# The experts of a mixture layer: dense over all tokens, and in three passes over sorted rows

## What was changed

`expert_layer` goes, and three parts take its place:

- `route_layer` does what `prepare` and `combine` did, for chunks c, c - 1 and c - 2 in one stage, and ranks the tokens of every expert (matmuls with a triangular matrix and with ones give the running counts). Each token's normalised row of 256 numbers is written twice to DRAM (`x_sorted`) by indirect DMAs of 128 rows from GpSimd, into the segments of its two experts. At the end a table says for each of 72 tiles at which row it starts and which expert it has. The residual stays in SBUF (`base`).
- `expert_tiles` runs 72 tiles of 256 rows: load, transpose, first layer, GELU, second layer, bias, store to `y_sorted`. The expert's number comes from the table into a register of each engine.
- `gather_outputs` fetches two rows for each token by indirect DMAs and sums them, with `base`, by matmuls with diagonal matrices that hold the shares.

The loops that were hardware loops over pairs of chunks are written out. The semaphores of the first two parts are handled in another way (`cleanup_on_exit`).

The diff, cut; the body of `expert_layer` goes as a whole:

```diff
-def expert_layer(nc, sems, ctx, x1, att, w, scale_col, own_bias, gates, out):
...
+ROWS = 2 * P
+SEG_TILES = B * L // ROWS
+SEG = B * L + ROWS
+TILES = 2 * B * L // ROWS + E_
...
+def route_layer(nc, sems, ctx, x1, att, w, scale_col, own_bias, weights, base, share, place, tile_at, x_sorted):
...
+            load_inputs(0)
+            load_inputs(1)
+            for dst, src in weights:
+                sp.dma_start(dst, src).then_inc(big_loaded, 16)
+            sp.wait_ge(set_up, 1)
+            for n in range(E_):
+                sp.dma_start(x_sorted[E_ * SEG + n * ROWS:E_ * SEG + (n + 1) * ROWS].rearrange("(h p) c -> p h c", p=P), zeros[:])\
+                    .then_inc(zeroed, 16)
+            for c in range(2, NCH):
+                sp.wait_ge(t2_ready, KT * (c - 1))
+                load_inputs(c)
+            sp.wait_ge(table_ready, 1)
+            for e in range(E_):
+                row = sp.value_load(tail_at[0:1, e:e + 1], min_val=0, max_val=E_ * SEG - ROWS)
+                sp.dma_start(x_sorted[bass.ds(row, ROWS)].rearrange("(h p) c -> p h c", p=P), zeros[:]).then_inc(zeroed, 16)
+            sp.wait_ge(zeroed, 16 * 2 * E_)
+            sp.wait_ge(big_loaded, 16 * len(weights))
+            for j in range(2):
+                sp.wait_ge(scattered[j], 16 * SCATTERS * (NCH // 2))
...
+            def copy_rows(g):
+                j = g % 2
+                act.wait_ge(rows_turned, g + 1)
+                if g >= 2:
+                    act.wait_ge(scattered[j], 16 * SCATTERS * (g // 2))
+                s.activation(rows[:, j], ps_x[:], ACT.Copy).then_inc(rows_copied, 1)
...
+            def stage(c, b, g):
+                if c is not None:
+                    log_and_inverse(c)
+                if g is not None:
+                    copy_rows(g)
+                    gate_exp(g)
+                if b is not None:
+                    square(b)
+                if c is not None:
+                    own_log(c)
+                if b is not None:
+                    rstd(b)
+                if c is not None:
+                    own_exp(c)
...
+            def pick_experts(g):
+                dve.wait_ge(logits_ready, g + 1)
+                v.tensor_copy(lg[:].rearrange("p t e -> p (t e)"), ps_g[:, 0:TT * E_]).then_inc(lg_copied, 1)
+                dve.wait_ge(lg_copied, g + 1)
                 v.memset(mark[:], 0.0)
                 for tt in range(TT):
...
+                    v.max(top[:, tt], lg[:, tt]).then_inc(pick_steps, 1)
+                dve.wait_ge(pick_steps, (2 * TT + 1) * g + TT)
                 v.memset(mark[:], 0.0)
                 for tt in range(TT):
...
+                    v.max_index(idx[:, tt], top[:, tt], lg[:, tt]).then_inc(pick_steps, 1)
...
+            def mark_experts(g):
+                dve.wait_ge(pick_steps, (2 * TT + 1) * (g + 1))
+                for r in range(2):
+                    v.tensor_tensor(pick[:, g, r], idf[:, :, r:r + 1].to_broadcast([P, TT, E_]),
+                                    iota[:].unsqueeze(1).to_broadcast([P, TT, E_]), ALU.is_equal).then_inc(place_steps, 1)
+                dve.wait_ge(place_steps, 4 * g + 2)
+                if g:
+                    dve.wait_ge(ranks_ready, g)
+                v.tensor_tensor(both[:], pick[:, g, 0], pick[:, g, 1], ALU.add).then_inc(both_ready, 1)
...
+            def add_segment(g):
+                dve.wait_ge(ranks_ready, g + 1)
+                v.tensor_tensor(rank[:], ps_g[:, TT * E_:2 * TT * E_].rearrange("p (t e) -> p t e", t=TT), seg_of, ALU.add)\
+                    .then_inc(rank_copied, 1)
...
+            def take_places(g):
+                dve.wait_ge(rank_copied, g + 1)
+                v.tensor_tensor(hit[:], pick[:, g], rank[:].unsqueeze(1).to_broadcast([P, 2, TT, E_]), ALU.mult)\
+                    .then_inc(place_steps, 1)
+                dve.wait_ge(place_steps, 4 * g + 3)
+                v.tensor_reduce(at[:, g], hit[:], AX.X, ALU.add).then_inc(place_steps, 1)
+                dve.wait_ge(place_steps, 4 * g + 4)
+                v.tensor_copy(seg_place[:, g], at[:, g]).then_inc(place_ready, 1)
+            def stage(c, b, g):
+                if b is not None:
+                    residual(b)
+                if c is not None:
+                    log_sum(c)
+                if g is not None:
+                    pick_experts(g)
+                if c is not None:
+                    own_less_sum(c)
+                if b is not None:
+                    subtract_mean(b)
+                if c is not None:
+                    own_below(c)
+                if g is not None:
+                    mark_experts(g)
+                if c is not None:
+                    normed_others(c)
+                if g is not None:
+                    shares(g)
+                    add_segment(g)
+                if c is not None:
+                    own_less_others(c)
+                if g is not None:
+                    take_places(g)
+                if c is not None:
+                    own_total(c)
+                if b is not None:
+                    times_rstd(b)
+                if c is not None:
+                    times_share(c)
+                if b is not None:
+                    add_normed(b)
+                if c is not None:
+                    plus_others(c)
...
+        @block.gpsimd
+        def _(pool):
+            for g in range(NCH):
+                j = g % 2
+                pool.wait_ge(place_ready, g + 1)
+                pool.wait_ge(rows_copied, g + 1)
+                for r in range(2):
+                    for tt in range(TT):
+                        nc.gpsimd.indirect_dma_start(x_sorted[:, :], bass.IndirectOffsetOnAxis(seg_place[:, g, r, tt:tt + 1], 0),
+                                                     rows[:, j, tt], None).then_inc(scattered[j], 16)
...
+            def ranks(g):
+                pe.wait_ge(both_ready, g + 1)
+                pe.wait_ge(seen_ready, g + 1)
+                pe.wait_ge(lg_copied, g + 1)
+                for tt in range(TT):
+                    dst = ps_g[:, (TT + tt) * E_:(TT + tt + 1) * E_]
+                    t.matmul(dst, tri[:], both[:, tt], start=True, stop=False)
+                    for before in range(tt):
+                        t.matmul(dst, count[:], both[:, before], start=False, stop=False)
+                    ins = t.matmul(dst, count[:], seen[:, g % 2], start=False, stop=True)
+                ins.then_inc(ranks_ready, 1)
+            def stage(c, b, g):
+                if g is not None:
+                    logits(g)
+                if c is not None:
+                    spread_sums(c)
+                if b is not None:
+                    project(b)
+                if c is not None:
+                    spread_shift(c)
+                if g is not None:
+                    turn_rows(g)
+                if b is not None:
+                    mean(b)
+                if g is not None:
+                    ranks(g)
+                if b is not None:
+                    variance(b)
...
+            pe.wait_ge(seen_ready, NCH + 1)
+            pe.wait_ge(rank_copied, NCH)
+            t.matmul(ps_g[:, 0:E_], count[:], seen[:, NCH % 2], start=True, stop=True).then_inc(counted, 1)
...
+def expert_tiles(nc, sems, ctx, w, w1, w2, b1, tile_at, x_sorted, y_sorted):
...
+            def load(i):
+                if i >= XS:
+                    sp.wait_ge(turned, i - XS + 1)
+                row = sp.value_load(tile_at[0:1, 0, i:i + 1], min_val=0, max_val=E_ * SEG + (E_ - 1) * ROWS)
+                sp.dma_start(xt[:, i % XS], x_sorted[bass.ds(row, ROWS)].rearrange("(h p) c -> p h c", p=P))\
+                    .then_inc(x_loaded[i % XS], 16)
+            def store(i):
+                sp.wait_ge(yo_ready, i + 1)
+                sp.dma_start(y_sorted[i * ROWS:(i + 1) * ROWS].rearrange("(h p) c -> p h c", p=P), yo[:, i % YS])\
+                    .then_inc(y_stored[i % YS], 16)
...
+            for i in range(TILES):
+                if i + AHEAD < TILES:
+                    load(i + AHEAD)
+                if i:
+                    store(i - 1)
+            store(TILES - 1)
...
+        @block.gpsimd
+        def _(pool):
+            for i in range(TILES):
+                e = pool.value_load(tile_at[0:1, 1, i:i + 1], min_val=0, max_val=E_ - 1)
+                if i >= 2:
+                    pool.wait_ge(h_ready, KT * (i - 1))
+                nc.gpsimd.tensor_copy(w1t[:, i % 2], w1[:, bass.ds(e, 1)].rearrange("p o k c -> p (o k) c")).then_inc(w1_copied, 1)
+        @block.scalar
+        def _(act):
+            for i in range(TILES):
+                j = i % 2
+                e = act.value_load(tile_at[0:1, 1, i:i + 1], min_val=0, max_val=E_ - 1)
+                if i >= 2:
+                    act.wait_ge(y_ready, i - 1)
+                for m in range(KT):
+                    act.wait_ge(h_ready, KT * i + m + 1)
```

(216 more changed lines are left out.)

589 lines of the change are left out of this document (283 added, 306 removed).

## The computation

```python
# _moe(tokens, router_w, w1, b1, w2, b2), with TOP_K = 2, 8 experts, D = 256
logits = tokens.astype(jnp.float32) @ router_w.astype(jnp.float32).T
probs = jax.nn.softmax(logits, axis=-1)
rw, re = jax.lax.top_k(probs, TOP_K)
rw = rw / jnp.maximum(rw.sum(-1, keepdims=True), 1e-12)
combine = jnp.zeros((N, E), tokens.dtype).at[jnp.arange(N)[:, None], re].set(rw)
out = tokens
for e in range(E):
    h = jax.nn.gelu(tokens @ w1[e] + b1[e], approximate=False)
    y = h @ w2[e] + b2[e]
    out = out + combine[:, e:e + 1] * y
# around it:
t = t + _L1_attn_ref(_ln_t(t), ...)
t = t + _L1_ffn_ref(_ln_t(t), ...)      # calls _moe
```

## Where the time went without the edit

| | |
|---|---|
| median of three runs | 7310.07 us (7303.1 to 7311.94) |
| the profiled execution | 7309.93 us |
| its span | 7307.7 us |
| mean granted clock of TensorE | 0.955 |
| PE busy over the span | 6696.4 us (92%) |
| DVE busy | 5750.8 us (79%) |
| ACT busy | 4048.8 us (55%) |
| POOL busy | 3633.9 us (50%) |
| HBM read, written | 314.24 MB, 78.21 MB |

### One profiled run, no edit

The page is one execution under the profiler, slowest core; times in us unless marked ns, Lnnn a source line. Parts: engine busy times, 40 slices in busy tenths (PEclk is TensorE's granted clock), DMA queues, the critical chain, the costliest instruction groups (busy, mean ns, idle before and its releaser), DMA issues. The chain is left out here.

```text
span 7307.7 us, 187918 instructions
## 1 busy us (share of the span) xinstructions
PE 6696.4 (92%) x70098; PEld 3621.6 (50%) x70098; DVE 5750.8 (79%) x8087; ACT 4048.8 (55%) x4504; POOL 3633.9 (50%) x1970
## 2 busy tenths in 40 slices
PE   5889888888888989999999999999999978999999
PEld 2333333333333446666665666666666653434443
DVE  5999999999994488888888888888888874444444
ACT  3555555555553436666666667676666653333333
POOL 1656566565660037677676767677776750000000
PEclk9989999899998979999999999999999988999999
DMA  2222222222224620101001010100001021211111
GB/s 89 82 75 78 76 77 82 75 77 76 78 81 134 189 63 11 38 11 32 17 17 31 9 40 9 40 9 24 24 16 33 11 73 59 78 52 58 73 52 67
DMA packets 186936, 403.95 MB, mean 55 GB/s; under 512 B 29827, under 2 KB 101855, under 8 KB 183530
## 3 DMA queue, kind: packets, MB, share of 16 engines
q1 hardware_dynamic: 186090, 392.56, 16.8%
HBM read 314.24 MB, written 78.21 MB: 54 GB/s over the span
## 5 line engine op out<-in xcount | busy, mean ns | idle before, releaser
L1244 DVE TENSOR_REDUCE at_mx<-at_ps_m 128x1 f32<-128x512 f32 x4184 | 2783.4, 690 | 520.3 <-PE at_ps_m L1335 436.8
L1234 ACT ACTIVATE at_ex<-at_ps_s,score_scale 128x1024 f32<-128x1024 f32 x2048 | 2276.2, 1114 | 1123.5 <-PE at_ps_s L1361 839.6
L1207 POOL TENSOR_TENSOR at_es<-at_ex 128x1024 f32<-128x1024 f32 x960 | 2280.7, 2378 | 935.8 <-ACT at_ex L1234 934.6
L1335 PE MATMUL at_ps_m<-at_k_max,at_q 96*32 96x512 f16 x16736 | 1803.8, 387 | 27.3 <-DVE at_identm L1271 17.3
L579 POOL TENSOR_TENSOR l_st<-l_st,l_bcb 128x1024 f32<-128x1024 f32 x512 | 1203.8, 2351 | 882.3 <-DVE l_last L480 565.5
L1361 PE MATMUL at_ps_s<-at_q,at_k_main 99*32 99x512 f16 x16392 | 1355.3, 382 | 23.7 <-issue 23.7
L1377 PE MATMUL at_ps_o<-at_ex,at_v 128*32 128x256 f32 x16384 | 1321.1, 381 | 13.5 <-issue 13.1
L502 DVE TENSOR_TENSOR_SCAN l_st<-l_dec,l_last,l_psd 128x512 f32<-128x512 f32 x1024 | 1248.7, 1258 | 1.9 <-ACT l_dec L387 1.7
L669 PE MATMUL l_psy<-l_st,l_ident 128*128 128x512 f32 x2064 | 1007.8, 637 | 227.5 <-POOL l_st L579 226.2
L669 PEld LDWEIGHTS l_psy<-l_st,l_ident 128*128 128x128 f32 x2064 | 409.7, 203 | 806.3 <-issue 490.1
L1335 PEld LDWEIGHTS at_ps_m<-at_k_max,at_q 96*32 96x32 f16 x16736 | 592.9, 96 | 372.2 <-DVE at_mx L1244 65.1
(11 more groups left out here) (222 smaller groups left out, 5021.9 us busy)
## 6 DMA issues: line engine op xcount, KB each, us to landing
l_bcb<-bc_rows SPq DMA_DIRECT2D x259, 512.0 KB, 3.7
ex_gb<-gates SPq DMA_DIRECT2D x17, 2048.0 KB, 7.0
at_v<-v_rows SPq DMA_DIRECT2D x36, 512.0 KB, 4.4
v_rows<-qkv_vt SPq DMA_DIRECT2D x64, 256.0 KB, 2.9
at_k_max<-k_parts SPq DMA_DIRECT2D x108, 128.0 KB, 2.7
at_k_main<-k_parts SPq DMA_DIRECT2D x108, 128.0 KB, 2.7
at_q<-q_parts SPq DMA_DIRECT2D x198, 64.0 KB, 2.0
l_xb<-in_x SPq DMA_DIRECT2D x18, 512.0 KB, 4.8
```

Of the source, the lines that this page charges most:

```text
L1207: g.tensor_tensor(es[:, i % ES], ex[:, e], ex[:, e + 1], ALU.add).then_inc(es_ready, 1)
L1234: nc.scalar.activation(ex[:, k % EX], ps_s[:, k % 2], ACT.Exp, scale=scale_col).then_inc(ex_ready, 1)
L1244: v.tensor_reduce(mx[:, par, u // (2 * QT), u % (2 * QT):u % (2 * QT) + 1], ps_m[:, slot % BANKS], AX.X, ALU.max)\
L1335: ins = t.matmul(ps_m[rows, slot % BANKS], q_st[c % QB][0:3 * HD, s, q * P + rows.start:q * P + rows.stop], k_max[:, s, kc * T:(kc + 1) * ...
```

## Expected

TensorE was taken to bound the last part, some 1,323 us. Tiles 405, routing 500 and gather 195 us sum to 1,100 us, 220 us less: 7,090 us predicted, range 6,910 to 7,250 us.

## Measured

Run time went down by 4.2%.

The changed kernel takes 6998.28 us (median of 4 runs, 6996.72 to 7002.72) against 7308.82 us of the kernel before (median of 4 runs, 7303.1 to 7311.94): a ratio of 0.9576, 95% interval 0.9561 to 0.9591. The profiled executions have spans of 6996.2 and 7307.7 us, 311.5 us apart.

What follows compares the result with a forecast made beforehand.

Steps and rivals of the forecast that it cites:

- The rival, that the rewritten preparation did it: Whole gain: comes from the preparation's shorter chains, without reciprocals and table loads, not from fewer product columns; no chance given.
- TensorE bounds the experts, and three quarters of its columns go: Last part: TensorE 94% busy, dense experts' matmuls 976 us; three quarters of their columns taken away.
- the sign and the size: Whole kernel: faster by over 0.2% with chance 0.90; last part 220 us below its 1,323 us.
- the sum of 3.6 us: Tile pass: TensorE per tile, from 576 matmuls at about 0.31 us and 288 transposes like those of 281 ns.
- Register loads and hand-overs, 2 us a tile: Tile pass: register loads and hand-overs, which no profile row prices, add 2 us to each tile, making 5.6 us.
- the 405 us forecast: Tile pass: 72 tiles at 5.6 us each, products, transposes, register loads and hand-overs together.
- Routing, 28 us a stage and 500 us in all: Routing pass: 16 full stages' worth at 28 us make 450 us; with weights, table and zeroed tails 500 us.
- Gather, 12 us a chunk and 195 us in all: Gather pass: three times 512 KB moved per chunk, 12 us a chunk, 195 us with its start.
- The strongest way to slower, 3 us for each indirect transfer: Routing and gather: 256 indirect transfers cost GpSimd some 3 us each, not 1.5; with slower tiles, about 7,500 us.

## Afterwards

### Why the prediction was right, and where it was not

The kernel was predicted at 7,090 us and took 6998.28 us, against 7308.82 us before.

The main cause: each token now goes through the products of its own two experts instead of all eight, and the experts' products were what TensorE spent its time on. They took 879 us of the last part's 1,320 us before (128 rounds of 6.87 us) and take 247 us after (72 tiles of 16 instructions of 0.214 us). With the tiles' products computed twice the kernel took 252.7 us more, so in the tile pass the products are paid in full. With the products, GELU and gate of six of the eight experts left out of the kernel before, and its preparation kept, it took 357 us less.

The rival, that the rewritten preparation did it, does not reach. In the kernel before TensorE waited for the preparation for only 69 us of its steady state and was idle for 56 us of the start-up, 125 us of a gain of 311 us, and with the two reciprocals of the preparation turned into copies the kernel gained 42 us. The new routing does not have fewer of the preparation's large matmuls either: twenty instructions of 512 columns a chunk in both. The preparation sets the time only once most of the products are gone: with two experts left in it, the kernel before took 54.6 us a chunk. In the changed kernel a stage of routing takes 30.8 us, and with its share of the tiles (4.5 x 3.856 = 17.4 us) and of the gather (10.2 us) a chunk takes 58.4 us. So the three passes are no faster than the old preparation with the products of two experts would be, though they do give each token its own two. How the gain would divide if each came without the other was not run. An estimate for the new kernel with all eight experts for every token: 256 tiles in place of 72 at 3.856 us each, 709 us more.

**TensorE bounds the experts, and three quarters of its columns go.** Right, and it made the sign and the size. The way the price was built was not. I set the 2,056 instructions of the profile against 576 matmuls of the program, but a float32 matmul is two instructions, so there are 1,152; and I halved the mean duration of 0.64 us to 0.31 us, which has the latency of overlapping matmuls in it, where the pitch is 0.214 us. The two slips cancelled in part: 2.5 us a tile for the products against 3.43 us measured. The transposes went the other way: four at 0.28 us each, the mean duration of a like instruction, make 1.1 us, against the 0.43 us that the tile has left beside its products. That the sum of 3.6 us came so near to the 3.856 us measured is luck.

**Register loads and hand-overs, 2 us a tile.** This is the step that failed. With the expert's number fixed in the program, and so no register load on four engines, a tile took 3.856 us as before, and TensorE was busy 40.00 of 40 us in both. So the loads cost nothing, and hand-overs leave TensorE no gap. The reason is read from the program and was not tested by itself: between a tile's two layers TensorE runs the first layer of the next tile, so that GELU has time, and each register load stands ahead of the waits for the tile's data. The pass took 294 us instead of the 405 us forecast, 111 us less. (72 tiles at 1.74 us less are 126 us; start and end of the pass, which the forecast had at 2 us, took 17 us.) With 18 us less in the gather and 36 us more in routing this makes 93 us, and the kernel came out 92 us below the 7,090 us predicted; part of the tile pass's excess was hidden by routing that was put too low.

**Routing, 28 us a stage and 500 us in all.** Right in mechanism, a little low: 30.8 us a stage, 536 us. I took the low clock from the old start-up, and it was the point: granted 0.68 over the pass's steady state. The shares were others: TensorE was busy 80% of that time, not the 42% of the old start-up, and VectorE 16 us a stage, where I had near 20. With 13 further matmuls per stage, put into TensorE's gaps and read by nobody, the clock was 0.92, the stage 23.9 us and the kernel 6895.35 us, so at least 103 us of the routing pass are the price of the clock, not of the work. The Trainium skill, page "TensorE: Matmul & The Clock Gate", Part 1, says that the default state of the array's clock is the throttled one and that activity releases it. By that rule, matmuls with no use shorten a ring that waits on TensorE, and the run with the 13 matmuls agrees.

**Gather, 12 us a chunk and 195 us in all.** Measured: 10.2 us and 177 us. I had reasoned by bytes and by TensorE and VectorE; the limit is GpSimd's issue, 1.25 us for each of eight transfers of 128 rows. With four transfers left out a chunk took 5.4 us. So 12 us came near for another reason than the one given, which is luck too. The Trainium skill, page "Perfetto Trace Analysis", section "DMA Instruction — SWDGE (GPSIMD)", says that the profiler's end of such an instruction is the end of descriptor generation, not of the data's movement. The trace fits: for the last transfer of the second chunk the chain of waits counts 3.73 us from the instruction's start to the landing, and the instruction itself lasts 0.95 us.

**The strongest way to slower, 3 us for each indirect transfer.** It did not come. A transfer took 1.25 us in the gather with the 0.30 us between two, and a scatter in routing 1.23 us on average, 1.53 us with the 0.30 us. GpSimd was no limit there: it stood idle for 382 us between the scatters, 347 us of that for the places to scatter to.

### What to carry to other kernels

When a kernel is bound by a matmul that is mostly multiplied by zero, count what stops being hidden: here 632 us of columns went and 321 us arrived. The gather pass (177 us) and the tiles' transposes, start and end (47 us) have no counterpart before, and the preparation, now a pass by itself with the ranking in it and at the lower clock, takes 95 us more. Price a matmul by its pitch in the timeline and not by its mean duration, and count its instructions in the profile. In a pass where TensorE and other engines wait for each other in a ring, look at the granted clock before looking at the operations.

### What the runs showed of the hardware

- More matmuls made a pass faster: 13 useless ones of 256 columns per stage took the granted clock from 0.68 to 0.92 and the kernel down by 103 us.
- TensorE was busy 80% of the routing pass by the profile and still held the lower clock for much of it; four instructions of one form (128x512, float32) took 1.88 us in one place of a stage and 3.76 us in another.
- A register load from SBUF on each of four engines, every 3.9 us, cost nothing that could be measured: 3.856 us a tile with and without.
- An indirect transfer of 128 rows of 1 KB took 0.95 us of GpSimd and 0.30 us to the next one, for most of the gathers and for 83 of the 128 scatters; the other 45 scatters took 1.25 to 1.99 us.
